# Evicting transposed LayerNorm tiles from PSUM on ScalarE alone, in a fused attention and ternary feed-forward layer

**Profiler page.** One profiled execution on the slowest core, in us unless ns is written; L12 is line 12 of the kernel. 1 busy time (PEld: TensorE's weight loads), 2 busy tenths in 40 slices (PEclk: granted clock), 3 DMA queues, 4 the chain that ended last, 5 costly groups with the idle time before them and its releaser, 6 DMA issues.

```text
span 3391.1 us, 37171 instructions; the slowest of 8 cores (3373.0 to 3391.1 us)
## 1 busy us (share of the span) xinstructions
PE 2564.2 (76%) x12132; PEld 1254.1 (37%) x12132; DVE 1453.0 (43%) x1884; ACT 1089.0 (32%) x1205; POOL 314.1 (9%) x593
## 2 busy tenths in 40 slices
PE   3467678678577687686622799999999999999990
PEld 2433245245244253332211344444444444444440
DVE  4534343443434434430145444445454545353534
ACT  3421131321412312300023643535252526261612
POOL 1001111010010110001100100101010101010100
PEclk9679888788788797859965899999999999999995
DMA  4469955564755655512333654536362626262615
GB/s 126 138 161 252 237 151 132 203 185 150 211 157 179 195 141 186 177 30 41 41 89 103 215 156 128 171 100 191 96 187 86 205 79 208 68 214 66 210 51 161
DMA packets 136954, 498.18 MB, mean 147 GB/s; under 512 B 15728, under 2 KB 40304, under 8 KB 112192
## 3 DMA queue, kind: packets, MB, share of 16 engines
q1 hardware_dynamic: 54176, 297.89, 26.2%
q0 software_dynamic: 82592, 197.93, 24.1%
HBM read 512.46 MB, written 16.84 MB: 156 GB/s over the span
## 4 chain that ended last, share of the span: by engine, by line
PE 43%; DMA 18%; DVE 17%; issue 11%; ACT 10%; DVEq 1%; POOL 0%; ACTq 0%; POOLq 0%; SPq 0%
PE R L1512 43%; DVE arena_d L1512 4%; DMA arena_x<-GateL 4%; DVE arena_b L1512 4%; ACT qmC L1512 4%; DMA arena_x<-UpL 3%; DVE stats L1512 2%; DMA hbufB<-WoR 2%; DVE stripB L1512 2%; ACT arena_d L1512 2%; ACT stripA L1512 2%; DVE absP L1512 2%; DMA arena_x<-xs 1%; DMA arena_x<-xq 1%; DMA arena_x<-DownR 1%
## 5 line engine op out<-in xcount | busy, mean ns | idle before, releaser
L1512 PE MATMUL R<-arena_c,arena_d 128*128 128x512 bf16 (+3 forms) x4480 | 1028.0, 383 | 64.1 <-DVE arena_d L1512 45.1
L1512 PEld LDWEIGHTS R<-arena_c,arena_d 128*128 128x128 bf16 x4480 | 441.5, 100 | 622.9 <-issue 132.8
L1512 PE MATMUL R<-arena_b,arena_d 128*128 128x512 bf16 x2048 | 448.4, 382 | 16.9 <-DVE arena_d L1512 16.9
L1512 DVE TENSOR_REDUCE absP<-arena_x 128x1 f32<-128x2048 f32 x128 | 291.6, 2282 | 203.0 <-DMA arena_x<-UpL 132.1
L1512 ACT ACTIVATE arena_d<-arena_x,s_up 128x1024 bf16<-128x1024 f32 x128 | 146.4, 1144 | 607.9 <-DVE arena_d L1512 591.2
L1512 PEld LDWEIGHTS R<-arena_b,arena_d 128*128 128x128 bf16 x2048 | 201.1, 98 | 264.1 <-issue 27.4
L1512 PE MATMUL R<-arena_d,arena_a 128*128 128x256 bf16 x2048 | 227.6, 274 | 26.9 <-DMA arena_d<-WvR 26.9
L1512 PE MATMUL R<-stripB,ones 128*128 128x512 bf16 x192 | 66.0, 403 | 236.5 <-ACT stripB L1512 236.5
L1512 DVE CAST arena_d<-R 128x256 bf16<-128x256 f32 (+1 forms) x192 | 98.5, 513 | 314.0 <-PE R L1512 312.6
L1512 DVE TENSOR_TENSOR down_acc<-down_acc,R 128x2048 f32<-128x2048 f32 x56 | 128.1, 2287 | 233.0 <-PE R L1512 233.0
L1512 DVE TENSOR_TENSOR arena_d<-arena_d,qmC 128x1024 bf16<-128x1024 bf16 x128 | 88.6, 692 | 315.4 <-ACT qmC L1512 315.4
(11 more groups left out here) (160 smaller groups left out, 2686.3 us busy)
## 6 DMA issues: line engine op xcount, KB each, us to landing
arena_x<-UpL SPq DMA_DIRECT2D x64, 1024.0 KB, 6.0
arena_x<-GateL SPq DMA_DIRECT2D x64, 1024.0 KB, 6.0
arena_x<-DownR SPq DMA_DIRECT2D x64, 1024.0 KB, 6.2
arena_x<-UpL SPq DMA_DIRECT2D x128, 512.0 KB, 4.6
arena_x<-GateL POOLq DMA_DIRECT2D x128, 512.0 KB, 4.7
arena_x<-DownR POOLq DMA_DIRECT2D x128, 512.0 KB, 5.8
arena_d<-WvR POOLq DMA_DIRECT2D x128, 64.0 KB, 4.6
arena_x<-xs SPq DMA_DIRECT2D x11, 512.0 KB, 4.5
```

The lines of the kernel that those rows point to most:

```text
L1512: ins = getattr(eng, m)(*a, **k)
```

**Timings so far.**

| what | before |
|---|---|
| time, median of 2 runs | 3479.22 us (3404.71 and 3553.73) |
| the profiled execution's own time | 3392.61 us |
| span of the profiled core (slowest) | 3391.1 us |
| busy: PE, DVE, ACT, POOL | 76%, 43%, 32%, 9% |
| window 120 to 180 us (first normalisation): PE, DVE, ACT busy | 30.37, 33.37, 29.21 us of 60 |
| window 1740 to 1800 us (second normalisation): PE, DVE, ACT busy | 11.52, 32.96, 19.91 us of 60 |
| first stage, PSUM evictions into arena_a: DVE; ACT | 32 x 688 ns; 32 x 597 ns |
| first stage, PSUM evictions into arena_b: DVE; ACT | 16 x 686 ns; 16 x 597 ns |

**Task.**

```python
x = x + _layernorm(_L0_attn_ref(_layernorm(x, axis=-1), Wq, Wk, Wv, Wo), axis=-1)
x = x + _layernorm(_L0_ffn_ref(_layernorm(x, axis=-1), W_up, W_gate, W_down), axis=-1)
# attention: 16 heads of 128; scores = (q @ k.T) * tril; softmax(scores / T**0.5); @ v; @ Wo
# ffn: wu, wg, wd = ternary_quant(...), scale = mean(|W|)
#      (silu(x @ wu.T) * (x @ wg.T)) @ wd.T
# x: (4, 2048, 2048) float32; W_up, W_gate: (8192, 2048); W_down: (2048, 8192)
```

**Modification.**

`emit_transposes` gets an argument, `evac`, whose default is "scalar". VectorE evicts the even groups only when it is "mixed". Neither caller passes it, so all four PSUM groups of each tile are evicted by ScalarE, in both normalisation stages, in the order of the groups.

```diff
-        def emit_transposes(hbuf, dstT, dst_width, t0):
+        def emit_transposes(hbuf, dstT, dst_width, t0, evac="scalar"):
             for grp in range((p.DC + 3) // 4):
                 nj = min(4, p.DC - grp * 4)
                 trb = psTr if grp % 2 == 0 else psTr2
...
-                if grp % 2 == 0:
+                if evac == "mixed" and grp % 2 == 0:
                     @sec("vector")
                     def _(v, w, grp=grp, nj=nj, trb=trb):
                         trb.rd(w)
```

**Outcome.** The edit hardly moved the run time (-0.45%).

| what | before | after |
|---|---|---|
| median of all timed runs | 3397.75 us (31 runs) | 3384.06 us (32 runs) |
| ratio after / before | | 0.9955, 95% interval 0.9941 to 0.9969 |
| profiled execution's own time | 3392.61 us | 3380.88 us |
| span of the slowest core | 3391.1 us | 3379.3 us |
| mean of the eight cores' spans | 3383.7 us | 3369.5 us |

The ratio leaves out executions in which cores had a lower clock and took longer, while the table's medians, and the median of two that stands ahead of the prediction, contain some of them. In time the ratio is 0.0045 x 3397.75 = 15.3 us less, with 10.5 to 20.0 us for the interval.

What follows compares the result with a forecast made beforehand. A ring of three buffers paces the first normalisation and ScalarE's queue limits the second's gain; matmuls pace neither. +8 - 12 = -4 us; from 3392.6 us profiled and 3404.7 us timed, it predicted 3398 us, range 3375 to 3470.

Steps and rivals of the forecast that it cites:

- Direction and main mechanism: Whole kernel: time about unchanged, -4 us; second normalisation gains because VectorE no longer holds the next residual add; within 2%: 0.91.
- the two starting times: Whole kernel before the change: the profiled 3392.6 us and the lower timed 3404.7 us, from which the forecast started.
- 1.8 us a tile, over seven tiles, -12 us: Second normalisation: add about 6.6 us sooner, but statistics wait for ScalarE, starting at 1774.8 instead of 1776.6; about -12 us.
- The step that failed on the inner tiles: Second normalisation: statistics wait for ScalarE's normalisation of attn_out, queued behind four evictions; start 1.8 us sooner per tile.
- +8 us in the first stage: First normalisation, 24 tiles: last transposes end 0.7 us later, so each tile costs 0.35 us more; +8 us.
- The factor of one half: First normalisation: the three-buffer ring turns once per two tile periods, so 0.7 us delay costs 0.35 us a tile.
- ScalarE becomes the pacer, +29 us: First normalisation: every tile pays 1.2 us for two more evictions, no second-stage gain; +29 us, 3430 us; no chance of its own.

**Why the prediction was right in direction and wrong in size and place.**

The main cause of the measured 0.45% (15 us) is the order of work on VectorE in the second normalisation stage, and nearly all of it falls on the last two of eight tiles. VectorE works strictly in its recorded order. Before the change it held the next tile's ready residual add back by 6.6 us per tile, behind two PSUM evictions that stood most of that time waiting for the transposes. With the evictions gone the stage took 135.4 us instead of 149.8. Two runs fix the cause: with the evictions left on VectorE and only the add moved ahead of them, the stage took 138.1 us and the kernel 0.9955 (0.9920 to 0.9989) of its time; with the evictions on ScalarE and VectorE held before the add until then, the stage took 149.2 us and the kernel 0.9997 (0.9958 to 1.0037). The two intervals overlap, so it is the stage's times that tell the runs apart.

The Trainium skill, page "Trainium Architecture — The Big Picture", section "Inside one NeuronCore", says that each engine has its own instruction stream and that engines synchronise only through semaphores. The traces agree: while VectorE stood before its evictions, TensorE and ScalarE worked on, and the add behind them, which needs nothing from them, began 6.8 us after VectorE's instruction ahead of the evictions in the old order and 0.6 us after the same instruction in the new one.

**Direction and main mechanism: right.** The prediction said that the time stays within 2%, slightly lower (3398 us, from -4 us), because VectorE would no longer hold the add. Measured: 0.9941 to 0.9969 of before. The 3398 us is not what the sum gives: the middle of the two starting times is 3398.7 us, and 4 us less is 3394.7 us. The median of after is 3384.06 us, 14 us below the forecast.

**"1.8 us a tile, over seven tiles, -12 us": total near by luck, terms wrong.** The second stage gave -14.4 us, but not in the way that was summed. The distance between the third and the fourth statistics of attn_out fell from 18.1 to 16.2 us, as forecast; the next four distances fell only from 18.3 to 18.0 us each. Counted from one normalisation of an x tile to the next, five inner distances gave -1.2 us together, for which the sum had 5 x 1.8 = 9 us. The tile before the last gave -3.7 us (13.8 to 10.1) and the last one -9.5 us (17.6 to 8.1), for which it had 1.8 us each.

**The step that failed on the inner tiles** is that the statistics were to wait for nothing but ScalarE's queue of evictions and normalisation. The x tile is also being spilled to HBM, and ScalarE's normalisation overwrites the buffer that the spill reads. The spill stands behind a load in both queues that issue DMAs, and GpSimd's load waits for its own first half. With the adds earlier, the normalisation began to wait for the spill, 11.6 us over six tiles on core 0. With the spill recorded ahead of the load this wait was gone, the inner tiles' distance went from 18.0 to 16.3 us and the stage to 126.5 us.

**The step that was missing on the last tiles** is the end of the loop. The prediction priced a steady period and used it for the last tiles as well, but no load of a later tile stands ahead of the last two spills, and there the earlier add paid more. In the old order the last add began only after the evictions of the tile ahead, so add, spill and statistics stood in the open: the last normalisation began 18.1 us after the one ahead of it on core 1, of which 5.74 us were idle time ended by the spill (5.3 us in the mean of the cores, 0.2 us after the change). An add that may start early hides all three behind the tile ahead. With the evictions left on VectorE and only the add moved ahead, the last distance was 10.5 us, so most of this too is the order. With the spill recorded ahead of the load the last two distances stayed at 10.1 and 8.1 us.

**"+8 us in the first stage": right in kind, too large.** The prediction let the last transposes, and with them the next load, come 0.7 us later, and charged half of that per tile. Over seven kernels the load left 3.41 us after the aggregate (the end of a tile's statistics) with ScalarE alone and 2.95 us with both engines, 0.46 us later, and the distance of tiles grew from 7.55 to 7.76 us, 0.21 us rather than 0.35. That is +5 us for 24 tiles. The factor of one half, for three buffers whose round of load, statistics and transposes takes two tile periods, held; the delay was mis-sized. On the rows of core 1 the first eviction began 0.67 us later (0.85 instead of 0.18 us after the start of the aggregate), was 0.09 us shorter, and the load left 0.56 us later. The sum took 0.8 us because it counted from ScalarE's first eviction before the change. Why the mean over all cores is 0.46 us stays open. With the change in the first stage alone the kernel took 1.0006 (0.9966 to 1.0046) of its time, so the loss is seen in the distances of tiles, not in the total.

**The rival "ScalarE becomes the pacer, +29 us": didn't occur.** ScalarE's busy share rose from 32% to 33%. In the first stage the statistics still waited for the load (4.99 us on a row of core 1), and the stage took 1.4 us more, not 29.

The sum with measured terms is -14.4 + 5 = -9.4 us; the ratio gives -15.3 us (-20.0 to -10.5). The profiles of before and after put only +1.4 us on the first stage. The rest, about 6 us, stays unexplained. It is less than what the untouched parts differ by between the single profiled executions of the seven kernels: 1497.4 to 1505.0 us for attention and output projection, 1502.7 to 1510.9 us for the feed-forward part.

**What to carry to other kernels.**

Where an engine runs in program order, ask of each wait what ready work stands behind it. Moving that work ahead gave 11.7 of 14.4 us here without moving the waiting instructions to another engine. Price the first, the inner and the last tiles of a short loop apart: of eight tiles, the last held two thirds of the gain and the last two nine tenths. And when a compute step comes earlier, look at once at the DMAs that free its buffers; a store recorded behind a load took back most of what the inner tiles could gain.

**What the runs showed of the hardware that was not expected.**

An eviction of 128 x 512 float32 from PSUM to bf16 took 597 ns on ScalarE and 688 ns on VectorE. The Trainium skill, page "Perfetto Trace Analysis", section "Optimizing Scalar/DVE Operations", gives a data-access overhead on PSUM of about 125 ns for VectorE and 51 ns for ScalarE; the order agrees. The two figures differ by 74 ns and the measured times by 91 ns, but these are whole instructions, so no run here shows the overhead by itself.

Half-tile transfers of 512 KB in the second stage took this long from issue to landing (view of the DMAs of after, core 1, 1740 to 1790 us):

```profile
arena_x<-xq SPq DMA_DIRECT2D x2, 512.0 KB, 4.6
x_spill<-arena_x SPq DMA_DIRECT2D x2, 512.0 KB, 5.3
arena_x<-xq POOLq DMA_DIRECT2D x2, 512.0 KB, 4.6
x_spill<-arena_x POOLq DMA_DIRECT2D x2, 512.0 KB, 5.4
```

That is not the price of a store by itself. With the spill recorded ahead of the load, core 1, 1725 to 1815 us, the same stores landed sooner:

```profile
x_spill<-arena_x SPq DMA_DIRECT2D x4, 512.0 KB, 2.7
x_spill<-arena_x POOLq DMA_DIRECT2D x4, 512.0 KB, 3.6
```

In the first view each store was issued about 0.5 us behind a load on the same queue (1743.17 and 1743.70 on SyncE's); in the second SyncE's store left 4.3 us ahead of the next load (1730.91 and 1735.23). Before the change SyncE's store left 2.4 us behind a load (1771.87 and 1774.27) and took 3.2 us in the median of four. So the time of a store went with what was issued just ahead of it, 5.3 us right behind a load and 2.7 us ahead of one; no run varied that distance alone. On the last tile of before, core 1, the normalisation was released 8.8 us after GpSimd had issued the store (1861.32 to 1870.15), with the first of several weight loads of 512 KB issued at the same moment on SyncE's queue; that these slowed it was not tested.
